# Two sign convolutions with group norms: transfers by pairs, convolution bands in a ring, all steady signs off VectorE

**Profiler page.** One profiled execution on the slowest core, in us unless ns is written; L12 is line 12 of the kernel. 1 busy time (PEld: TensorE's weight loads), 2 busy tenths in 40 slices (PEclk: granted clock), 3 DMA queues, 4 the chain that ended last, 5 costly groups with the idle time before them and its releaser, 6 DMA issues.

```text
span 234.5 us, 5183 instructions; the slowest of 8 cores (229.9 to 234.5 us)
## 1 busy us (share of the span) xinstructions
PE 179.6 (77%) x1666; PEld 165.5 (71%) x1666; DVE 183.8 (78%) x305; ACT 150.7 (64%) x287; POOL 47.8 (20%) x75
## 2 busy tenths in 40 slices
PE   6036768800099998889999999999999899999951
PEld 6035757800088888888888888888888888888840
DVE  6912289900059999999999999999999999999881
ACT  0053798000948888888888888888888888855300
POOL 8920012000111121211111111112222211111000
PEclk9755879975559999999999999999999999999985
DMA  3499999999999889999999999998984444444444
GB/s 80 107 214 248 232 249 165 133 209 213 205 262 259 335 264 327 314 371 263 363 322 299 362 279 374 261 336 260 304 291 154 150 154 150 149 139 144 140 138 137
DMA packets 8377, 54.86 MB, mean 234 GB/s; under 512 B 1322, under 2 KB 1770, under 8 KB 6754
## 3 DMA queue, kind: packets, MB, share of 16 engines
q1 hardware_dynamic: 8206, 54.51, 81.4%
q10 hardware_dynamic: 144, 0.01, 0.0%
HBM read 28.19 MB, written 26.31 MB: 232 GB/s over the span
## 4 chain that ended last, share of the span: by engine, by line
PE 40%; issue 16%; DMA 14%; ACT 13%; DVE 7%; SPq 3%; ACTq 2%; POOL 2%; POOLq 0%; DVEq 0%
PE slots L513 36%; DMA blocks<-x 13%; ACT unread L340 12%; PE slots L489 4%; POOL pair_sums L309 2%; DVE rows L204 2%; SPq L231 2%; DVE blocks L446 2%; DVE sum_rows L404 1%; ACT unread L328 1%; DMA row_taps<-k 1%; SPq L211 1%; DVE signs L437 1%; PE slots L472 1%; DVE row_taps L382 0%
## 5 line engine op out<-in xcount | busy, mean ns | idle before, releaser
L513 PE MATMUL slots<-signs,bands 113*128 113x224 bf16 x1536 | 162.4, 266 | 8.5 <-DVE signs L437 4.2
L513 PEld LDWEIGHTS slots<-signs,bands 113*128 113x128 fp8e4 x1536 | 149.6, 100 | 15.4 <-issue 9.6
L437 DVE SCALAR_TENSOR_TENSOR signs<-slots,means,blocks 112x448 bf16<-112x448 f32 x128 | 78.8, 680 | 3.8 <-DVE means L426 0.8
L340 ACT ACTIVATE unread<-slots 112x896 bf16<-112x896 f32 x64 | 58.0, 912 | 33.5 <-PE slots L513 33.5
L446 DVE TENSOR_TENSOR blocks<-blocks,slots 112x896 f32<-112x896 f32 x64 | 69.5, 1087 | 9.7 <-PE slots L513 6.7
L328 ACT ACTIVATE unread<-blocks 112x896 bf16<-112x896 f32 x64 | 60.1, 946 | 21.0 <-DMA blocks<-x 21.0
L296 POOL TENSOR_SCALAR signs<-compared 112x896 bf16<-112x896 bf16 x30 | 29.1, 968 | 100.3 <-ACT compared L350 100.3
L489 PEld LDWEIGHTS slots<-pair_sums,averager 112*112 112x112 f32 x64 | 9.1, 182 | 36.3 <-issue 36.2
L350 ACT ACTIVATE compared<-blocks,minus_means 112x896 bf16<-112x896 f32 x30 | 31.1, 1035 | 4.2 <-DVE minus_means L428 4.0
L489 PE MATMUL slots<-pair_sums,averager 112*112 112x4 f32 (+1 forms) x64 | 10.7, 238 | 29.7 <-POOL pair_sums L309 28.8
L309 POOL TENSOR_TENSOR pair_sums<-pair_sums,conv_sums 112x2 f32<-112x2 f32 x32 | 6.2, 195 | 74.1 <-ACT unread L340 74.1
(11 more groups left out here) (22 smaller groups left out, 27.1 us busy)
## 6 DMA issues: line engine op xcount, KB each, us to landing
out<-blocks SPq DMA_DIRECT2D x31, 784.0 KB, 9.2
blocks<-x SPq DMA_DIRECT2D x13, 1568.0 KB, 14.5
blocks<-x SPq DMA_DIRECT2D x12, 392.0 KB, 7.5
bands<-band_rows SPq DMA_DIRECT2D x4, 445.4 KB
out<-blocks SPq DMA_DIRECT2D x2, 392.0 KB, 3.1
bands<-band_rows SPq DMA_DIRECT2D x4, 148.7 KB
band_rows<-rows SPq DMA_DIRECT2D x1, 448.4 KB
band_rows<-rows SPq DMA_DIRECT2D x1, 152.2 KB
```

The source lines that it names most:

```text
L340: nc.scalar.activation(unread[1][:, i % RING, :, :], slot_of(i), ACT.Copy, accum_out=conv_sums[:, p % SUMS, i % PAIR:i % PAIR + 1]).then_i ...
L437: nc.vector.scalar_tensor_tensor(sign_of(1, i, channels), slot_of(i)[:, channels, :], mean1_of(i), item(i)[:, channels, :], ALU.add, ALU.i ...
L513: last = nc.tensor.matmul(slots[:, p % SLOTS, c, 0:PAIR * W], bands[:, at:at + M], signs[layer][:, p % RING, c, :, dx:dx + W], start=(laye ...
```

**Starting point.**

- median of 3 runs: 233.83 us (233.81 to 234.96)
- profiled execution, its own time: 236.04 us; span of its slowest core 234.5 us, of the others 229.9 to 232.7 us
- busy share of the span: PE 77%, VectorE 78%, ScalarE 64%, GpSimd 20%
- DMA queue of SyncE: 54.51 MB, 81.4% of 16 engines' span
- ScalarE in the 40 slices: `0053798000948888888888888888888888855300`
- granted clock in the 40 slices: `9755879975559999999999999999999999999985`
- 45 to 58 us: PE busy 1.13, VectorE 2.17, ScalarE and GpSimd 0.00 us; clock 0.67; DMA share 0.94 at 191 GB/s
- 100 to 130 us: PE busy 27.5, VectorE 28.6, ScalarE 25.4, GpSimd 5.7 us; DMA share 1.01 at 321 GB/s
- 130 to 160 us: PE busy 27.7, VectorE 28.6, ScalarE 24.5, GpSimd 6.7 us; DMA share 1.01 at 323 GB/s
- 190 to 220 us (stores only): PE busy 27.7, VectorE 28.7 us; DMA share 0.44 at 142 GB/s
- bands from the scratch: 4 transfers of 148.7 KB, later 4 of 445.4 KB
- VectorE's even sign, 112x896: 0.70 us x30 (0.68 in the steady stretch)
- GpSimd's clip, 112x896 bf16: 0.97 us x30; its fill of 28x4100 words once, 3.51 us

**Reference program.**

```python
# twice: x = x + conv(sign(gn(x)), sign(k));  x: (16, 112, 112, 256) f32, k: (3, 3, 256, 1)
def sign(x): return jnp.where(x >= 0, 1, -1)
def gn(v, G=32, eps=1e-5):               # 8 channels of one image form a group
    g = v.reshape(B_, H_, W_, G, C_ // G)
    m = jnp.mean(g, axis=(1, 2, 4), keepdims=True)
    s = jnp.var(g, axis=(1, 2, 4), keepdims=True)
    return ((g - m) / jnp.sqrt(s + eps)).reshape(v.shape)
out = jax.lax.conv_general_dilated(sign(x), sign(k), window_strides=(1, 1), padding='SAME',
                                   feature_group_count=C, ...)    # depthwise 3x3
```

**Change tried.** The input is laid out, loaded and stored by pairs (items 0 to 5 singly, then pairs, 15 buffers); a load is issued after each pair's store, 8 pairs ahead. The bands lie in a ring of two regions of one channel group each: group 0's are loaded first, by two queues, and those of groups 1 to 3 during the groups before them. The order of the first fills differs. From pair 2 on, GpSimd makes the even item's sign in two passes: (x - mean) * 2^120 to bf16, then the clip to -1..0 that it already did for the odd item; it does this ahead of the next pair's total. VectorE makes only the first four signs of layer 0.

```diff
-BLOCK = 4
-BLOCKS = ITEMS // BLOCK
...
+GROUP_ROWS = GROUP * LAYERS
+GROUP_BANDS = GROUP_ROWS * BAND_ROW
+REGION = GROUP_BANDS + M - PITCH + 1
+ROW_W = M + REGION
+BAND_RING = 2
...
-BUFFERS = 7
 PAIR = 2
 PAIRS = ITEMS // PAIR
-BLOCK_PAIRS = BLOCK // PAIR
+GROUP_PAIRS = N // PAIR
+BUFFERS = 15
+FETCHED = 8
+SINGLE_PAIRS = 3
+SINGLE = SINGLE_PAIRS * PAIR
...
+PLACE_PAIR, STORE_ROWS_PAIR, LOAD_BANDS_PAIR = 0, 1, 3
+WARM_UP = (50, 14, 4)
 RING = 2
 SUMS = 8
 HALVED = 1
-CONSTANTS = 7
+CONSTANTS = 9
+FIRST_FILLS = 2
 DMA = 16
+STEEP = 2.0 ** 120
...
+        def place_taps(g):
+
+            row = rows[:, M:M + GROUP_BANDS].rearrange("r (c d t) -> r c d t", d=TAPS, t=PITCH)
             for dy in range(TAPS):
-                nc.vector.tensor_scalar(row[:, :, :, TAPS - 1 - dy], row_taps[:, first:end, dy, :],
-                                     -4.0, None, ALU.mult, saturate=False).then_inc(signal, 1)
...
+                nc.vector.tensor_scalar(row[:, :, :, TAPS - 1 - dy], row_taps[:, g, :, dy, :],
+                                        -4.0, None, ALU.mult, saturate=False).then_inc(taps_placed, 1)
...
+        def load_bands(queue, g, parts):
+
+            for h in range(parts.start * COPIES, parts.stop * COPIES, COPIES):
+                src = bass.AP(band_rows.tensor, g * ROW_W + M + 1 - h, [[GROUPS * ROW_W - 1, COPIES], [1, REGION - 1]])
+                queue.dma_start(bands[h:h + COPIES, g % BAND_RING, 0:REGION - 1].bitcast(BYTE), src
+                                ).then_inc(bands_loaded[g], DMA)
+
+        def load_sums(queue, g):
+            queue.dma_start(bands[H:H + 1, g % BAND_RING, 0:GROUP_BANDS].bitcast(BYTE).rearrange("p (c t) -> p c t", c=GROUP_ROWS),
+                            sum_rows[g * GROUP_ROWS:(g + 1) * GROUP_ROWS, 0:BAND_ROW].bitcast(BYTE)
+                            ).then_inc(bands_loaded[g], DMA)
...
-            def load(b):
-                if b >= BUFFERS:
-                    sp.wait_ge(stored[b % BUFFERS], b // BUFFERS * BLOCK_PAIRS * DMA)
-                sp.dma_start(blocks[:, b % BUFFERS, :, :, :], x[b]).then_inc(loaded[b % BUFFERS], DMA)
...
+            def load_item(i):
+                sp.dma_start(item(i), x[i // PAIR, :, i % PAIR, :, :]).then_inc(first_loaded[i], DMA)
+
+            def load(p):
+                if p >= BUFFERS:
+
+                    sp.wait_ge(stored[p % BUFFERS], p // BUFFERS * DMA)
+                sp.dma_start(pair(p), x[p]).then_inc(loaded[p % BUFFERS], DMA)
 
             def store(p, channels):
...
+                sp.dma_start(out[p, :, :, channels, :], pair(p)[:, :, channels, :]).then_inc(stored[p % BUFFERS], DMA)
+
+            def store_rows(g):
+                sp.wait_ge(taps_placed, TAPS * (g + 1))
+                sp.dma_start(band_rows[:, g, :], rows[:, :].bitcast(BYTE)).then_inc(rows_stored, DMA)
+
+            sp.dma_start(row_taps[:, :, :, :, :].rearrange("r g c a b -> r (g c a b)"),
+                         bass.AP(k.tensor, 0, [[0, COPIES], [1, GROUPS * GROUP_ROWS * TAPS * TAPS]])
+                         ).then_inc(row_taps_loaded, DMA)
+            load_item(0)
+            store_rows(0)
+            load_item(1)
+            sp.wait_ge(constants_set, CONSTANTS)
+            sp.wait_ge(rows_stored, DMA)
+            load_bands(sp, 0, slice(0, 2))
             sp.wait_ge(sum_rows_ready, 3)
-            load_sums(sp, FIRST_ROWS, BAND_ROWS, OTHERS_AT, other_sums)
-            sp.wait_ge(other_taps_placed, TAPS)
-            sp.dma_start(band_rows[:, FIRST_ROW_W:], rows[:, FIRST_ROW_W:].bitcast(BYTE)).then_inc(other_rows_stored, DMA)
-            for i in range(BEFORE_OTHERS, SINGLE):
-                load_first(i)
-            sp.wait_ge(other_rows_stored, DMA)
-            load_bands(sp, OTHERS_AT, BAND_W, other_bands)
-            for b in range(SINGLE_BLOCKS, BUFFERS):
-                load(b)
+            load_sums(sp, 0)
+            for i in range(PAIR, SINGLE):
+                load_item(i)
+            for p in range(SINGLE_PAIRS, FETCHED):
+                load(p)
             for p in range(PAIRS):
                 if halved(p):
                     for half in range(HALVES):
@@ -265,43 +246,44 @@
                 else:
                     sp.wait_ge(added, HALVES * (p + 1))
                     store(p, slice(0, GROUP))
-                b, q = divmod(p, BLOCK_PAIRS)
-                if q == BLOCK_PAIRS - 1 and b >= 1 and b - 1 + BUFFERS < BLOCKS:
-                    load(b - 1 + BUFFERS)
+                if p + FETCHED < PAIRS:
+                    load(p + FETCHED)
+                g = p // GROUP_PAIRS + 1
+                if g < GROUPS and p % GROUP_PAIRS == STORE_ROWS_PAIR:
+                    store_rows(g)
+                if g < GROUPS and p % GROUP_PAIRS == LOAD_BANDS_PAIR:
+                    sp.wait_ge(rows_stored, DMA * (g + 1))
+                    if g >= BAND_RING:
+
+                        sp.wait_ge(conv1_ready, HALVES * GROUP_PAIRS * (g - 1))
+                    load_bands(sp, g, slice(0, H // COPIES))
+                    load_sums(sp, g)
...
         @block.gpsimd
         def _(pool):
...
+            fills = [(averager[:, :], 1.0 / (H * W * GROUP)),
+                     (bands[96:H + 1, :, GROUP_BANDS:].bitcast(F32), 0.0),
+                     (signs[0][96:H + 1, 1, :, :, :].bitcast(F32), twice(0xBF80))]
+            fills += [(signs[1][96:H + 1, r, :, :, :].bitcast(F32), twice(0x3F80)) for r in range(RING)]
+            fills += [(signs[layer][0:H, :, :, :, edge:edge + 1], beside)
+                      for layer, beside in enumerate((-0.5, 0.5)) for edge in (0, W + 1)]
+            pool.wait_ge(first_ones_set, 1)
+            for count, (where, value) in enumerate(fills):
+                if count == FIRST_FILLS:
+
+                    pool.wait_ge(taps_placed, TAPS)
+                if count:
+                    pool.wait_ge(constants_set, count)
+                nc.gpsimd.memset(where, value).then_inc(constants_set, 1)
+
             def clip0(i):
 
-                p = i // PAIR
-                pool.wait_ge(conv0_ready, p - RING + 1)
-                pool.wait_ge(compared_ready, scalar_signs(i + 1))
-                nc.gpsimd.tensor_scalar(sign_of(0, i, slice(0, GROUP)), compared[:, :, :], 0.0, -1.0,
-                                        ALU.min, ALU.max).then_inc(sign0_clipped, 1)
-            for p in range(PAIRS):
-                if p >= 1 and p - 1 + SLOTS < PAIRS:
-                    for i in range((p - 1 + SLOTS) * PAIR, (p + SLOTS) * PAIR):
-                        if by_scalar(i):
-                            clip0(i)
+                nc.gpsimd.tensor_scalar(sign_of(0, i, slice(0, GROUP)), (compared if i % PAIR else steep)[:, :, :],
+                                        0.0, -1.0, ALU.min, ALU.max).then_inc(sign0_ready, 1)
+
+            def total(p):
                 pool.wait_ge(conv_sum_ready, PAIR * (p + 1))
                 if p >= SUMS:
 
@@ -309,19 +291,36 @@
                 nc.gpsimd.tensor_tensor(pair_sums[:, p % SUMS, 0:PAIR], image_sums(p), conv_sums[:, p % SUMS, :],
                                         ALU.subtract).then_inc(totals_ready, 1)
 
+            total(0)
+            for p in range(PAIRS - 1):
+                if p + SLOTS < PAIRS:
+                    even, odd = (p + SLOTS) * PAIR, (p + SLOTS) * PAIR + 1
+                    pool.wait_ge(minus_means_ready, p + 1)
+                    if p:
+
+                        pool.wait_ge(sign0_ready, PAIR * p)
+                    nc.gpsimd.tensor_scalar(steep[:, :, :], item(even), minus_mean0(even), STEEP,
+                                            ALU.add, ALU.mult).then_inc(steep_ready, 1)
+                    pool.wait_ge(conv0_ready, p + 1)
+                    pool.wait_ge(steep_ready, p + 1)
+                    clip0(even)
+                    pool.wait_ge(compared_ready, p + 1)
+                    clip0(odd)
+                total(p + 1)
...
             def compare(i):
-                p = i // PAIR
-                act.wait_ge(minus_means_ready, p - SLOTS + 1)
-                if scalar_signs(i):
-                    act.wait_ge(sign0_clipped, scalar_signs(i))
-                nc.scalar.activation(compared[:, :, :], item(i), ACT.Sign,
-                                     bias=minus_means0[:, p % SLOTS, i % PAIR:i % PAIR + 1]).then_inc(compared_ready, 1)
+                p = i // PAIR - SLOTS
+                act.wait_ge(minus_means_ready, p + 1)
+                if p:
+
+                    act.wait_ge(sign0_ready, PAIR * p)
+                nc.scalar.activation(compared[:, :, :], item(i), ACT.Sign, bias=minus_mean0(i)).then_inc(compared_ready, 1)
 
             act.dma_start(taps[:, :, :], k.rearrange("c l a b -> (c l) a b")).then_inc(taps_loaded, DMA)
-            act.wait_ge(zeros_set, 1)
-            act.wait_ge(sum_rows_ready, 3)
-            load_sums(act, 0, FIRST_ROWS, 0, first_sums)
+            act.wait_ge(idle_set, 1)
```

(147 more changed lines are left out.)

130 lines of the change are left out of this document (40 added, 90 removed).

**Effect.** Run time went down by 9.2%.

The changed kernel took 213.26 us (median of 4 runs, 210.90 to 213.78) beside 234.25 us before (median of 4): ratio 0.908, 95% interval 0.901 to 0.916. It is 9% faster. The profiled execution took 213.78 us; the span of its slowest core is 212.2 us, of the others 207.1 to 211.9 us.

What follows compares the result with a forecast made beforehand. The prediction took a steady loop of PE, ScalarE and GpSimd (5.59 us a pair) plus an early hole as the time: 233.8 - 20 for the hole + 2.5 for load waits gives 216.5 us, range 211 to 229.

Steps and rivals of the forecast that it cites:

- its aftermath: After ScalarE's wait for item 12: the next pair interval is 7.7 us instead of 5.6, and one later is 6.3.
- the hole: ScalarE's 18.29 us wait for item 12 delays pair 3's means by 17.4 us; with slower later intervals, some 20 us regained.
- 2.5 us for load waits: Added to the forecast for likely short waits for loads, from a charge of 2 to 3 us.
- The charge of 2 to 3 us: Later band loads share a queue moving 322 GB/s at best where pairs need 287; short load waits cost 2 to 3 us.
- The prediction kept 5.59 us: Steady stretch: PE's order is unchanged, so a pair still takes 5.59 us from one means matmul to the next.
- Taking the even sign from VectorE: Steady stretch: removing this 0.68 us of VectorE work shortens nothing in the loop of PE, ScalarE and GpSimd.
- The feared way to a slower kernel: GpSimd's float32 pass takes 3.4 us, a pair about 6.8 us, the kernel about 250 us; chance of slower 0.10.
- The forecast of 1.0 to 1.5 us: GpSimd's float32 pass for the even sign was expected to take 1.0 to 1.5 us, with about 2 us available.

**Why the prediction was right, and where it missed.**

**Main cause: the bands of the later groups lay in front of item 12.** The prediction said that ScalarE stood still for 18.3 us because item 12, part of a four-item load, was queued behind 1.78 MB of convolution bands that nobody needs before pair 8. That held. It put this and its aftermath at 20 us, which was somewhat too much (see below). In the kernel before, with only this band load moved behind the block loads, the wait fell to 2.5 us and the time from 235.9 to 222.4 us: 13.5 us, nearly two thirds of the 21 us gained. It is a net figure: on the slowest core PE then waited 3.5 us for late bands at pair 8, which the changed kernel avoids by loading them group by group. The reverse agrees: the changed kernel with all bands loaded at the start took 224.1 us and waited 8.25 us for item 12 again. The size of the loads is the second part: with the bands left in front and items 12 to 15 loaded as four single items, the kernel before took 229.9 us, 6.0 us less. The two parts are not simply additive, since moving the bands leaves only 2.5 us of the wait for smaller loads to take.

The mechanism is the order in the queue. The four block loads were issued from 27.06 us on and their median time to landing in the first 60 us was 41.2 us; the stores issued behind them took 41.2 us as well. The block with item 12 took 31.4 us from issue to landing, as the chain that ended last shows in the kernel before:

```profile
27.06 31.42 DMA blocks<-x
```

In the kernel with the bands behind the blocks, that block was issued at 25.79 us and was there for ScalarE at 42.76, 17 us later. The Trainium skill, "DMA: Bandwidth & Descriptors", section "Two DMAs through the same engine are not ordered", says that descriptors of one queue of one engine start in order, though their writes are not ordered; the 31.4 and 17 us fit such an order, while the traces do not show the starts themselves.

**The estimate of 20 us for the hole, less 2.5 us for load waits, was about right in sum.** From the means of pair 0 to those of pair 9 the slowest core gained 12.8 + 3.2 = 16.0 us (the median core 15.7), against 17.5 forecast. Some 0.9 us of that is the 0.1 us of each pair told below, and not the hole.

**The charge of 2 to 3 us was put in the wrong place.** It was for the three later band loads, squeezed into a queue near its limit. After 34.2 us ScalarE waited for no load on any core: from 64 to 100 us the changed kernel moved 323 GB/s, where its pairs need 292 (1.6 MB in 5.49 us). That loads eight pairs ahead cover the rest is likely and was not tried. The waits for loads came earlier instead. Pairs 0 to 3 took 18.8 us in the median of the cores, against 3 x 5.49 = 16.5 us. On the slowest core they took 22.0 us: 3.3 us of the excess are two waits for loads (2.29 and 0.99 us), and about 1.6 us is a lower granted clock, 0.57 from 39 to 43 us, under which the 24 matmuls of conv0 took 4.04 us instead of 2.40. The prediction had no such term for the changed kernel.

**Missed: the earlier start.** The prediction gave the start no term. The means of pair 0 came 5.3 us earlier (29.1 to 23.8 us). Timeline of the kernel before, 0 to 37 us:

```profile
4.38 3.32 DVE L204 TENSOR_SCALAR rows<-row_taps 28x48 fp8e4<-28x48 f32 x3
...
8.35 3.51 POOL L286 MEMSET rows<- 28x4100 uint32 x1
...
9.11 2.78 DVE L404 TENSOR_SCALAR sum_rows<-tap_sums 64x3 fp8e4<-64x3 f32 x1
...
11.98 0.62 ACTq L215 DMA_DIRECT2D bands<-sum_rows  x1
...
14.61 0.95 ACT L328 ACTIVATE unread<-blocks 112x896 bf16<-112x896 f32 x1
...
20.42 4.64 PE L513 MATMUL slots<-signs,bands 113*128 113x224 bf16 x24 [1.89 <-DMA bands<-zeros]
```

VectorE's rows of sums for the bands were ready only at 11.9 us. ScalarE waited for them and issued two small loads, at 11.98 and 12.63 us, when SyncE had just begun to issue four items on its own queue (11.85 us); they took 5.8 and 7.5 us to land, and conv0 waited for them until 20.4 us. Behind them ScalarE summed the first item only at 14.6 us (5.9 us in the changed kernel), so that VectorE's sign of item 1 was ready at 18.9 us: an earlier landing alone would have moved conv0 by no more than some 1.5 us there, an estimate from these rows. In the changed kernel the sums go ahead of items 2 to 5, the signs are ready at 12.9 us, and conv0 starts at 15.8 us. With that one 5.3 KB load put behind the four items, the changed kernel began conv0 at 21.6 us, the means of pair 3 came 4.6 us later in the median of the cores, and the ratio to the kernel before went from 0.908 to 0.922, some 3 us, by intervals that overlap; the median core's span grew by 4.9 us. I had expected at most 2 us.

What made the sums late before is read from the traces and was not tried alone: VectorE's three operations that place the taps took 3.3 us while GpSimd filled tiles, and 0.48 us in the changed kernel, where GpSimd holds its fills back; and the last operation for the sums ended at 11.89 us, when a GpSimd fill of 3.51 us ended at 11.86. The Trainium skill, "SBUF — State Buffer", section "Who interferes with whom", says that VectorE in a 2-port mode, which tensor_scalar can enter, and GpSimd shut each other out of a shared port for a whole instruction; these durations and ends agree with such a contention, though neither trace shows the mode.

**Missed: 0.1 us of each pair.** The prediction kept 5.59 us because the loop of means, conv0, conv sums and total has no VectorE work in it. The loop was read rightly, but one link of it got shorter: with one semaphore for all signs of layer 0, PE passes one wait less between the means matmul and conv0, and a pair takes 5.49 us. One extra wait that is always already met, put back there, brought 5.59 us back, and the kernel took 216.8 us, ratio 0.924 (0.915 to 0.933). From pair 9 to pair 30 this is 1.8 us between the kernels before and after, and 2.3 us between the changed kernel with and without that wait.

**Taking the even sign from VectorE gained nothing by itself,** as forecast. With the sign back on VectorE the changed kernel took 215.0 us, ratio 0.912 (0.904 to 0.921), and pairs 9 to 30 took 118.4 us, the same as with the extra wait alone (118.5 us). That run has one wait more on PE than the changed kernel, too, which explains the longer pair without VectorE.

**The feared way to a slower kernel did not come.** It supposed a float32 pass of 3.4 us on GpSimd, by the rate of one early comparison (1.64 us for 432 elements). The pass took 1.015 us for 896 elements, three passes and the total 3.1 us of 5.49, and the total still waited for ScalarE (43.9 us of idle time over 32 of them). The forecast of 1.0 to 1.5 us held. The Trainium skill, "GPSIMD Engine Reference", section "Engine selection", says that one-input elementwise work there is roughly at line rate. Here the pass took 1.13 ns an element, beside 0.78 ns for VectorE's sign of the same tile (0.70 us), so the trace agrees roughly. The prediction's price of this way was itself a little high: 3.4 us and two clips of 0.97 exceed the 4.25 us at hand by 1.1 us, which makes a pair of 6.7 us and not 6.8.

In sum, 216.5 us was forecast (233.8 - 20 + 2.5 is 216.3) and 213.3 us measured. The errors were gains not seen (5.3 us at the start, 1.9 us from pair 9 to pair 31), against 1.5 us too much forecast for the hole and 0.9 us lost at the end, which stays unexplained; what is left lies between the traces and the medians, since the slowest core's span fell by 22.3 us and the median time by 21.0 us. That the forecast came within 3.2 us is in part luck: it missed 7.2 us of gains, and the other differences took back about half of that.

**What to carry to other kernels.**

When one queue carries everything, a bulk load that is needed late must not stand in front of one that is needed soon: look for the engine whose idle time ends with a landing, and add up what was issued ahead of that transfer, at the rate that the engines reached while it passed (here, as an estimate, 1.78 MB at about 150 GB/s, 12 us). It must still come before its first use: put behind all loads, the bands held up pair 8 by up to 3.5 us. The smallest load can hold the start as well: 5.3 KB behind four items cost 3 to 5 us of the whole. And in a loop that bounds the kernel, count the semaphore waits between its links, also those that are always met.

**What the runs showed of the hardware.**

- A wait on PE that was already met cost 0.1 us of each pair when it stood between the means matmul and the first matmul of conv0 (5.49 to 5.59 us a pair).
- With the DMA engines full, the share of the bands' transfers, which read DRAM at byte offsets, brought the rate down to 137 to 164 GB/s from 36 to 48 us, where block loads and stores in the same stretch moved 235 to 258 GB/s. Which property of them does it was not tried.
- GpSimd's tensor_scalar took 1.015 us from float32 and 0.95 us from bf16 for 112x896, while its comparison and subtraction of 28x432 float32 had taken 1.64 us. A rate read from another operation was off by a factor of 3.4 an element.
- Even in the changed kernel TensorE was granted less than its full clock after stretches with waits: 0.58 from 14 to 20 us, and on the slowest core 0.57 from 39 to 43 us, after it had been busy 5.3 of the 9 us before. The 24 matmuls of conv0 took 4.0 us at 15.77 and again at 39.11 us, against 2.40 us at the granted clock of 1.00 in the steady stretch. On six of the eight cores the clock stayed at 1.00 from 34 to 52 us.
